# Ten query tiles ahead of the attention, and the first key tiles channel by channel

**Trace summary.** One profiled execution on the slowest core, in us unless ns is written; L12 is line 12 of the kernel. 1 busy time (PEld: TensorE's weight loads), 2 busy tenths in 40 slices (PEclk: granted clock), 3 DMA queues, 4 the chain that ended last, 5 costly groups with the idle time before them and its releaser, 6 DMA issues.

```text
span 4920.7 us, 103719 instructions; the slowest of 8 cores (4891.5 to 4920.7 us)
## 1 busy us (share of the span) xinstructions
PE 4464.7 (91%) x37679; PEld 2079.4 (42%) x38304; DVE 2241.6 (46%) x3965; ACT 2988.8 (61%) x3716; POOL 421.0 (9%) x864
## 2 busy tenths in 40 slices
PE   6889998899899989999999999899999999888888
PEld 2334444444444444444444444444444444333333
DVE  4531134353625364463525354644435454656453
ACT  2238988776667667585768567676768575314311
POOL 1000001010101001010101010000001010101100
PEclk9999998999999999999999999999999999999999
DMA  7976553657574554634443635534443636343354
GB/s 153 157 157 147 141 160 121 171 153 182 167 191 136 175 172 137 209 129 149 135 157 129 217 122 179 177 128 152 131 154 131 221 128 192 111 150 117 127 186 164
DMA packets 288022, 764.23 MB, mean 155 GB/s; under 512 B 33584, under 2 KB 82736, under 8 KB 286512
## 3 DMA queue, kind: packets, MB, share of 16 engines
q1 hardware_dynamic: 256368, 638.92, 42.0%
q0 software_dynamic: 31168, 118.64, 10.2%
HBM read 716.55 MB, written 137.49 MB: 174 GB/s over the span
## 4 chain that ended last, share of the span: by engine, by line
PE 68%; ACT 12%; issue 8%; DVE 6%; DMA 5%; DVEq 0%; SPq 0%; POOL 0%; another core or an unknown queue 0%; ACTq 0%; POOLq 0%
PE pF L938 18%; PE pF L952 11%; PE pO L773 9%; PE pS L742 9%; ACT MP L1295 7%; PE pF L869 4%; PE pF L863 2%; PE pF L828 2%; PE pF L802 2%; PE pO L790 2%; DMA Mxr<-R 2%; ACT Mgel L1286 1%; PE pS L1522 1%; PE pS L754 1%; DMA Pxsp<-xT 1%
## 5 line engine op out<-in xcount | busy, mean ns | idle before, releaser
L1295 ACT ACTIVATE MP<-pS 128x1024 bf16<-128x1024 f32 x2048 | 1976.6, 1030 | 883.3 <-PE pS L744 866.8
L938 PE MATMUL pF<-Mhw,Mwr 128*128 128x512 bf16 x5394 | 1285.4, 384 | 52.0 <-DVE Mu L1226 9.7
L742 PE MATMUL pS<-MQ,MKT 64*128 64x512 bf16 x2048 | 687.9, 385 | 117.2 <-ACT MP L1295 89.2
L938 PEld LDWEIGHTS pF<-Mhw,Mwr 128*128 128x128 bf16 x5632 | 523.6, 99 | 629.8 <-issue 89.8
L773 PEld LDWEIGHTS pO<-MV,MP 128*128 128x128 bf16 x16384 | 571.6, 98 | 405.2 <-issue 403.1
L773 PE MATMUL pO<-MV,MP 128*128 128x65 bf16 x16384 | 726.2, 195 | 1.2 <-ACT MP L1295 1.0
L744 PE MATMUL pS<-MQ,MKT 64*128 64x512 bf16 x2048 | 693.0, 387 | 0.0
L952 PE MATMUL pF<-Mu,Mwr 128*128 128x512 bf16 x2704 | 619.7, 380 | 14.4 <-DVE Mu L1226 5.9
L1226 DVE SCALAR_TENSOR_TENSOR Mu<-pF,b1t,Mgel 128x512 bf16<-128x512 f32 x352 | 262.8, 750 | 369.5 <-PE pF L938 368.0
L742 PEld LDWEIGHTS pS<-MQ,MKT 64*128 64x128 bf16 x2048 | 146.1, 94 | 592.5 <-issue 577.6
L1220 DVE COPY Mgel<-pF 128x512 f32<-128x512 f32 x352 | 242.8, 691 | 334.0 <-PE pF L938 329.5
(11 more groups left out here) (130 smaller groups left out, 3983.8 us busy)
## 6 DMA issues: line engine op xcount, KB each, us to landing
Mwr<-wsc SPq DMA_DIRECT2D x512, 512.0 KB, 4.3
Mwr<-wsc SPq DMA_DIRECT2D x256, 352.0 KB, 4.2
MV<-vd SPq DMA_DIRECT2D x128, 520.0 KB, 6.4
MKT<-ktd SPq DMA_DIRECT2D x128, 512.0 KB, 4.7
wsc<-wall POOLq DMA_DIRECT2D x64, 512.0 KB, 7.6
zs<-Mz POOLq DMA_DIRECT2D x128, 256.0 KB, 3.4
Mxr<-zs SPq DMA_DIRECT2D x128, 256.0 KB, 5.4
Pxsp<-xT SPq DMA_DIRECT2D x8, 2048.0 KB, 16.2
```

The source lines that it names most:

```text
L742: pe.matmul(S[:, 0:512], K[0:64, i * 128:(i + 1) * 128], Q[0:64, hh * 512:(hh + 1) * 512], start=True, stop=True, tile_position=(0, 0))
L938: x = pe.matmul(self.f_bank(e + (0,))[:, :], slot[:, c0:c0 + 128], hw[:, c * 512:(c + 1) * 512], start=c == 0, stop=c == 7)
L1295: a.activation(P[:, :], S[:, :], AF.Exp, scale=0.125).then_inc(self.s_exp, 1)
```

**Starting point.**

| | before |
|---|---|
| median of 3 runs | 5076.77 us (4953.78 to 5290.52) |
| profiled execution: time | 4922.24 us |
| profiled execution: span of its slowest core | 4920.7 us |
| TensorE busy (matmul) | 4464.7 us, 91% |
| ScalarE busy | 2988.8 us, 61% |
| VectorE busy | 2241.6 us, 46% |
| chain that ended last | TensorE 68%, ScalarE 12%, issue 8%, VectorE 6%, DMA 5% |

**Computes.**

```python
x = x + attention(layernorm(x), Wq, Wk, Wv, Wp, bp)      # 16 heads of 64, all 4096 keys
x = x + ffn(layernorm(x), ...)                           # two layers of local attention and a gated MLP

def attention(query, Wq, Wk, Wv, Wp, bp):
    q = einsum('bnd,hde->bhne', query, Wq) / sqrt(64)
    k = einsum('bmd,hde->bhme', query, Wk)
    v = einsum('bmd,hde->bhme', query, Wv)
    attn = softmax(einsum('bhne,bhme->bhnm', q, k))
    ...
```

**Change tried.** The planner does not start a unit before 17 us of its own clock, so it sets ten query tiles (of blocks 1 and 2) at the head of the list. These ten are copied into the last ten places of OT, the buffer of transposed attention outputs, in place of gel; a semaphore of their own tells that they are stored, and it is waited for before OT's places are used and before the queries are loaded. VectorE's wait for the last projection stores, and the constants that it writes behind it, come after the ten tiles. SyncE issues the tables, the x tiles and the first six weight loads after the first step's last unit, behind the loads for the third step. In the projection, the first six key tiles of block 0 are made together, channel tile by channel tile, each as soon as VectorE has written that channel tile; the statistics matmuls of block 1 come after six tiles of block 0, not after four.

```diff
@@ -160,7 +160,7 @@
         self.pe = self.dve = self.act = 0.0
         self.bank, self.done, self.expd, self.odone = [0.0, 0.0], {}, [], {}
         self.opened, self.left, self.parts = {}, [], {}
-        self.pairs = False
+        self.pairs, self.first_kv = False, 17.0
         self.split = {'qp': 4, 'wp': 2, 'q': 2, 'k': 2, 'v': 2}
         self.slot(None, None, 256)
         for a in range(17):
@@ -386,7 +386,7 @@
             if B and not inA and not (B[0][0] == 'w2' and A) and (inB or self.fits(b0)):
                 opts.append((0 if inB else self.ready(b0), 2, B))
             if self.locals or self.gnext < goal:
-                t = self.expd[-2] if len(self.units) >= 2 else 0
+                t = self.expd[-2] if len(self.units) >= 2 else self.first_kv
                 if self.avs < len(self.units) - 2:
                     t = max(t, self.expd[self.avs])
                 opts.append((t, -1 if due else 1 if not (A or B) else 3, None))
@@ -452,6 +452,9 @@
                 if e[2] == 1:
                     use_xr(('r', e[1], e[3]), at)
         self.nring = len(self.ring)
+        lead = self.order[:[e[0] for e in self.order].index('qk')]
+        self.nq0 = len([e for e in lead if e[0] == 'qp'])
+        assert self.nq0 <= OTR - 2
         for k in range(1, self.nring):
             self.last[k] = max(self.last[k], self.last[k - 1])
 
@@ -623,10 +626,11 @@
         self.s_x = [sem('x_ld0'), sem('x_ld1')]
         self.s_wk, self.s_wq, self.s_wv = sem('wk_ld'), sem('wq_ld'), sem('wv_ld')
         self.s_xb, self.s_x2, self.s_st, self.s_vr = sem('xb'), sem('x2'), sem('x_stats'), sem('x_var')
-        self.s_A0, self.s_h0 = sem('x_rstd'), sem('x_norm')
+        self.s_A0, self.s_h0, self.s_hc = sem('x_rstd'), sem('x_norm'), sem('x_norm_tile')
         self.s_pj, self.s_evd, self.s_eva = sem('proj_mm'), sem('proj_evac_v'), sem('proj_evac_a')
         self.s_pst = [sem('proj_st0'), sem('proj_st1')]
         self.s_pq = sem('proj_q_st')
+        self.s_qe = sem('q_early_st')
         self.s_qs = [sem(f'q_st{i}') for i in range(GEL)]
         self.s_wc = [sem(f'wcast{i}') for i in range(7)]
         self.s_w = [sem(f'ring{i}') for i in range(RING)]
@@ -968,17 +972,12 @@
         self.proj_v(v, own)
         v.wait_ge(self.s_evd, 68)
         v.wait_ge(self.s_eva, 68)
-        v.wait_ge(self.s_pst[0], 48 * 4)
-        v.wait_ge(self.s_pst[1], 48 * 4)
-        v.wait_ge(self.s_pq, 16)
-        for t in self.halo:
-            v.memset(t[:, :], 0.0)
-        for l in range(2):
-            for i in range(2):
-                x = v.memset(self.Vw[l][i].rearrange("p m h e -> p (m h) e")[:, :, 64:65], 1.0)
-        own.sig(x)
-        own.sync()
+        nq = 0
         for e in PLAN.order:
+            if e[0] == 'qp':
+                nq += 1
+                if nq == PLAN.nq0 + 1:
+                    self.main_consts_v(v, own)
             if e[0] == 'av':
                 u = PLAN.units[e[1]]
                 if u[0] == 'G' and u[2] == 15:
@@ -1014,6 +1013,19 @@
             elif e[0] == 'w2' and e[4] == 1:
                 self.w2_v(v, own, e)
 
+    def main_consts_v(self, v, own):
+
+        v.wait_ge(self.s_pst[0], 48 * 4)
+        v.wait_ge(self.s_pst[1], 48 * 4)
+        v.wait_ge(self.s_pq, 16)
+        for t in self.halo:
+            v.memset(t[:, :], 0.0)
+        for l in range(2):
+            for i in range(2):
+                x = v.memset(self.Vw[l][i].rearrange("p m h e -> p (m h) e")[:, :, 64:65], 1.0)
+        own.sig(x)
+        own.sync()
+
     def onorm_v(self, v, own, s):
         n = PLAN.o['G', s]
         On = self.On[s // 2 % 2].rearrange("p (q h e) -> p q h e", h=2, e=64)
@@ -1044,12 +1056,14 @@
 
     def q_tile(self, e):
 
-        k = (e[1] - 1) * 8 + e[2]
+        k = (e[1] - 1) * 8 + e[2] - PLAN.nq0
+        if k < 0:
+            return k, self.OT[:, (k + OTR) * 512:(k + OTR + 1) * 512]
         return k, self.gel[k % GEL].bitcast(BF16)[:, 0:512]
 
     def q_stores(self, i, n):
 
-        return len(range(i, n, GEL))
+        return len(range(i, n - PLAN.nq0, GEL))
 
     def qp_v(self, v, e):
         k, tile = self.q_tile(e)
@@ -1059,6 +1073,8 @@
         v.tensor_copy(tile, self.f_bank(e + (0,))[:, :]).then_inc(self.s_fv, 1)
 
     def otr_v(self, v, e):
+        if e[1] == OTR - PLAN.nq0:
+            v.wait_ge(self.s_qe, 16 * PLAN.nq0)
         v.wait_ge(self.s_f, self.f_count(e + (0,)))
         v.tensor_copy(self.ot(e[1]), self.f_bank(e + (0,)).bitcast(BF16)[:, 0:512]).then_inc(self.s_fv, 1)
 
@@ -1387,21 +1403,20 @@
         self.nload, self.nx, self.groups = 0, 0, set()
         for s in range(2):
             self.step_y(y, s)
-        self.table_y(y, 0)
-        for _ in range(XR):
-            self.xr_y(y)
-        for _ in range(RING):
-            self.ring_y(y)
         for at, e in enumerate(PLAN.order):
             if e[0] == 'av':
                 u = PLAN.units[e[1]]
                 if u[0] == 'G' and u[2] == 15 and u[1] + 2 < STEPS:
                     y.wait_ge(self.s_o, PLAN.o['G', u[1]] + 1)
                     self.step_y(y, u[1] + 2)
+                if u == ('G', 0, 15):
+                    self.first_loads_y(y)
             if e[0] == 'qp':
                 k, tile = self.q_tile(e)
                 y.wait_ge(self.s_fv, self.f_done(e + (0,)))
-                y.dma_start(out=G['qd'][e[1]][e[2]], in_=tile).then_inc(self.s_qs[k % GEL], 16)
+                y.dma_start(out=G['qd'][e[1]][e[2]], in_=tile).then_inc(self.s_qe if k < 0 else self.s_qs[k % GEL], 16)
+            if not self.nload:
+                continue
             while self.nload < PLAN.nring and PLAN.last[self.nload - RING][0] <= at:
                 y.wait_ge(self.s_f, PLAN.last[self.nload - RING][1])
                 self.ring_y(y)
@@ -1413,6 +1428,13 @@
                 y.wait_ge(self.s_kf, a * 4)
                 self.table_y(y, a)
 
+    def first_loads_y(self, y):
+        self.table_y(y, 0)
+        for _ in range(XR):
+            self.xr_y(y)
+        for _ in range(RING):
+            self.ring_y(y)
+
     def xr_free(self, y, k):
         key = self.xseq[k]
         if key[0] == 'x':
@@ -1429,6 +1451,7 @@
         if s % 2 == 0:
             pr = s // 2
             if pr >= 8 and pr % 8 == 0:
+                y.wait_ge(self.s_qe, 16 * PLAN.nq0)
                 for i in range(GEL):
                     y.wait_ge(self.s_qs[i], 16 * self.q_stores(i, pr))
             src = G['qd'][pr // 8][pr % 8].rearrange("(t e) n -> e t n", t=2)
@@ -1504,14 +1527,24 @@
         banks = self.proj_banks()
         pe.wait_ge(self.s_cv, 1)
         self.stats_pe(pe, 0)
+        pe.wait_ge(self.s_wk, 128)
+        for c in range(NCH):
+            pe.wait_ge(self.s_h0 if c == 7 else self.s_hc, 1 if c == 7 else c + 1)
+            for t in range(6):
+                x = pe.matmul(banks[t], self.Wk[c][:, t * 128:(t + 1) * 128],
+                              self.hP[0][:, c * 512:(c + 1) * 512], start=c == 0, stop=c == 7)
+                if c == 7:
+                    x.then_inc(self.s_pj, 1)
         for s in range(8):
             pe.wait_ge(self.s_h0, s + 1)
             h = self.hP[s]
             for i, t in enumerate(self.tiles(s)):
                 T = self.tile0(s) + i
                 bank = banks[T % 6]
-                if i == 4 and s < 7:
+                if i == (4 if s else 6) and s < 7:
                     self.stats_pe(pe, s + 1)
+                if T < 6:
+                    continue
                 if s == 0 and t % 8 == 0:
                     pe.wait_ge((self.s_wk, self.s_wq, self.s_wv)[t // 8], 128)
                 if T >= 6:
@@ -1554,6 +1587,8 @@
         i = v.tensor_tensor(self.hP[s][:, c * 512:(c + 1) * 512], t[:, :], self.B0[:, :], op=ALU.add)
         if c == 7:
             i.then_inc(self.s_h0, 1)
+        elif s == 0:
+            i.then_inc(self.s_hc, 1)
 
     def evac_out(self, s, t):
         b = s % 2
```

**Effect.** Run time stayed within half a per cent, down by 0.38%.

| | before | changed |
|---|---|---|
| median of 13 runs each | 5211.72 us (4933.26 to 5495.9) | 4933.61 us (4917.77 to 5470.17) |
| ratio, undisturbed runs | 1 | 0.9962, 95% interval 0.9949 to 0.9975 |
| profiled execution: time, span | 4922.24, 4920.7 us | 4923.74, 4922.2 us |

Faster by 0.38%, about 19 us (12 to 25 by the interval).

The account below looks back on a forecast made before the run. It took transfers to bound the start, exponentials the first 256 units and TensorE later stages; 6 + 11 + 4 = 21 us off the lowest timed 4954 gave about 4933, predicted as 4930 us, range 4885 to 5060.

Parts of the forecast that it names:

- The removed wait, 4 us: Query load after the gap: weight loads moved behind the second pair's loads no longer stretch it to 14.88 us; 4 us saved.
- Gap, filling: Before the first scores: ten query tiles, 17.3 us, fill TensorE's 18.77 us idle wait without delaying the loads.
- Gap, return of 11 us: First 256 units: relieved of query tiles, they become limited by exponentials, 264 us; 11 of ScalarE's 18 idle us come back.
- Start, 6 us kept of 11: Start of projection: early key tiles move 10 to 12 us into idle time; transfers leave 6 of about 11 us.
- The way to slower that was named: Transfers eat the earlier start and the altered list opens two or three 14.88 us waits in later stages: 4984 us.

**Why the prediction was wrong in its terms, though its sum came out near.**

The change made the kernel 0.38% faster (ratio 0.9962, interval 0.9949 to 0.9975). The largest part that is shown is the early start: with the first key tiles taken channel by channel and nothing else, the kernel took 0.9978 of before (0.9967 to 0.9990), 10.9 us less. The ten leading query tiles with the moved loads, alone, gave 1.0006 (0.9983 to 1.0029): they fill 17.4 us of idle TensorE time, and the burst of 13 loads put behind the third step's loads takes it back. With the same loads issued piece by piece between the others (called loads spread below) the whole change gave 0.9942 (0.9927 to 0.9957). How much of the 0.38% the leading tiles bring beside the start is not settled: 0.9978 times 1.0006 is 0.9984, and the intervals allow for the rest.

The forecast was a sum of 21 us, 0.4%, made of 6 us at the start, 11 us from the gap, and 4 us of a wait for queries removed; 4930 us, range 4885 to 5060, within 2% with a chance of 0.91. About 19 us were measured, but not by these terms. The step that failed is the last one: that moving the 13 loads behind the third step's loads takes a wait away and costs nothing. Gap and wait together were to give 15 us; the stretch from the first to the 256th exponential became 1.1 us shorter (276.3 against 277.4). With the 10.9 us of the start that makes 12, the lower end of the measured 12 to 25; what the rest is was not traced. That the sum came out near is partly luck. So is the 4930: it is the lowest of three times before, 4954, less 21 and rounded, and stands 2.9% under the median of those three, 5076.77, where its own sum says 0.4%; four of the 13 times before now lie between 4933.26 and 4957.23.

- The removed wait, 4 us: the sign was wrong, and this is the largest error. The wait it named did go: before, the third step's scores waited 3.3 us for their queries (mean of the eight cores), in the changed kernel 0.23 us at most. But the weight loads now stood in front of the fourth step's keys and values, for which the scores waited 7.5 us (10.06 on core 3), and under the same burst TensorE stopped for another 7.3 us (8.08 on core 3) because, as far as the next but one section shows it, its instructions came late. The stretch from the 32nd to the 64th exponential took 50.9 us instead of 38.8, and 32.8 with the loads spread. The forecast asked whose loads the burst had delayed, and not whose it would delay next.
- Gap, filling: right. Ten tiles were put at 17.3 us and took 17.43, and the first scores did not wait for them.
- Gap, return of 11 us, since "the exponentials become the limit" at 264 us for 256: the limit was wrong, and the return too small. With the loads spread the 256 units took 261.5 us with the early start and 257.0 without it, 16.9 and 20.7 less than on the same chip without leading tiles (278.4 and 277.7). TensorE's busy time in this stretch fell by as much as the tiles take (272.8 to 255.0 us with the early start), and it stayed busy for 97 to 99% of it: it remained the limit. In the changed kernel 15 exponentials in a row took 14.12 us, 0.94 each, though the page's mean for one is 1030 ns: consecutive ones overlap. The 28 in 28.86 us that the forecast used showed the pace of TensorE's work between them, not ScalarE's own.
- Start, 6 us kept of 11, since "x loads and stores then wait on transfers": not refuted. 10.9 us were kept, but the interval, 4.9 to 16.3 us, holds 6. The third x load waits until an earlier block has been normalised, so the early block pulls it forward: it is issued at 56.5 us instead of 65.1 (means of the eight cores), and block 2 begins 8 us earlier in every trace with the early start (81.2 to 81.6 us, against 89.5 to 90.3). Two blocks on, the traces part. The fifth x load is issued at 137.6 to 144.0 us with the early start and lands at 166.4 to 167.9; without it it is issued at 148.3 to 153.8 and lands at 166.8, 167.2 and 170.6 in three traces, against which nearly all of the lead is gone, and at 175.1 in the fourth, the only one known to be from the chip on which the 10.9 us were measured. How much the transfers eat, and whether it depends on the chip, stays open.
- The way to slower that was named, the planner's altered list opening new waits later on: it did not happen. From the first output projection on, the list is the same entry for entry. A wait of the size that it named did appear, through SyncE's queue.

**What to carry to other kernels.**

A block of loads that nobody needs soon is still in front of everything behind it in its queue: moved as a block, it moved the wait to the next consumer; issued piece by piece between the urgent loads, it removed most of that wait. A gap that is filled with work from a later stage pays only as far as that stage is bound by the engine that is relieved, so look at what starts one or two steps later before counting it. And a high DMA share in a stage (0.82 here) does not tell how much of an earlier start its transfers will eat: try the earlier start alone, and follow the lead from block to block.

**What the runs showed of the hardware.**

- The same kernel has a mean span of 4924.9 us on one chip (15 undisturbed runs) and 4908.4 us on another (12): 0.33%, nearly as much as the whole change. What differs between the chips stays open.
- In the changed kernel, from 300 to 640 us, TensorE stopped 13 times for more than 1.5 us for what the profile calls issue: once between two product matmuls on each of the eight cores (2.6 to 8.1 us; on core 3 in the middle of a unit's eight, where no instruction waits for a semaphore), and on five cores ahead of scores (2.6 to 5.3 us). The packets of the DMA trace show what ended them. Its queue q8 moves instructions, in packets of 16 KB, 327 of them in the run. In core 3's stop, from 378.51 to 386.59 us, there is one, from 383.95 to 385.15 (the queue's line for that window: packets, MB, share of 16 engines):

```profile
q8 instruction: 1, 0.02, 0.9%
```

All 13 stops end 0.9 to 1.6 us after such a packet has ended. So do the ten such stops in the same stretch of the other traces: five with the burst and the old start, two and three with the loads spread. Of the 80 other waits over 2 us there, over all eight traces, only four do. So TensorE was waiting for its instructions, as far as this agreement shows it; that q8 is its queue is inferred from it. The Trainium skill, in "Runtime: NRT & Kernel Launch", section "Instruction fetch mechanics", says that each engine's sequencer fetches its instructions through a DMA queue of its own while it executes, and that the cost of crossing from one block to the next is mostly hidden; in these 23 cases it was not. What made the packets late is not shown: with the burst in its old place there was no such stop.
- The time that SyncE takes to issue one load is not fixed: 4.12 us for the fourth step's keys behind the burst and 0.32 us for the fifth step's, 0.59 to 4.93 us for each of the six weight loads. It is not the burst alone: with the loads spread the fourth step's keys took 4.39 us to issue.
